# Weights cut one stage ahead, the last tile's sums on TensorE, and masked maxima over paired keys

## The chip, the cores and the metric

The kernel runs on one core of a Trainium2 chip. The metric is the device time of one execution in microseconds. A core has TensorE (PE, with its weight loads PEld beside it), VectorE (DVE), ScalarE (ACT) and GpSimd (POOL); SyncE (SP) issues all DMAs of the part told of here. The engines meet at semaphores only.

## The reference, cut to what matters

Two layers of a decoder, 512 tokens of width 512, with a context of 8192 tokens. Layer 0 is cross attention, a windowed convolution and a ternary feed-forward network (FFN); layer 1 is causally masked cross attention, self attention and a gated FFN. The change touches the end of layer 0 and all of layer 1:

```python
# layer 1, cross attention: 16 heads of 32, 512 queries; the causal mask hides every context key after the query's index
q = (layernorm(x) @ Wq.T + bq)            # k, v from the context, with Wk, bk, Wv, bv
scores = q @ k.T / sqrt(32) + triu(-inf, k=1)
x = x + (softmax(scores) @ v) @ Wo.T + bo
# self attention: the same without a mask, ternary weights times a scale
# gated FFN: hidden 1536, int32 weights / 127
h = silu(layernorm(x) @ wg.T) * (layernorm(x) @ wu.T)
x = x + h @ wd.T
```

Because of the mask, queries 128t to 128t+127 (tile t, of four) see keys 0 to 128(t+1)-1 at most, so of the 8192 context keys only the first 512 count here.

## The kernel before, in words

Each stage is a function that writes one instruction stream per engine; the order inside a stream is as written, and a stage begins on an engine when its stream is through with the stage before and the semaphores of `done` (or of `prepared`, `room_free`, `probs_free`) have come. A matrix product in full precision is three products in fp32r of parts: high times high, low times high, high times low (`split_product`, line 41 in the trace). So every operand has to be cut: ACT copies it to an fp32r tile (high part), and DVE or POOL subtracts that from the raw one (low part).

`ternary_ffn` (names `tf_`, lines 1303 to 1507) is the last stage of the first block. Its first product is over when `h_full` is 16; then DVE scales the hidden tiles (L1455, L1460), ACT rounds them to bf16 (L1380), PE multiplies (L1497) and DVE adds to `x` (L1463). A barrier of all engines parts the two blocks.

`attention_layer` runs twice, as `xc` (cross, causal) and `sa` (self). Its first half:
- SP loads the raw weights (L1601), then, in `xc`, the keys `k_hi` (L1614), the values (L1616) and the stacked keys `ks` (L1619, 12 DMAs). In `xc` the wait for `w_in` (L1611) stands ahead of the keys.
- DVE normalises x, PE transposes it (L1799), ACT and DVE cut it into `side` (L1675, L1716). In `xc` ACT cuts the high part of Wq (L1666), POOL and DVE half of the low part each (L1637, L1711). PE projects the queries (48 matmuls of line 41), ACT and DVE cut them (L1686, L1689, L1722), and SP stacks them into `qs` (L1627, 12 DMAs).
- The maxima: for each of 4 groups and 4 query tiles there are two "pairs" n, each of two heads that lie in two of the eight PSUM banks; three pairs of banks (`MX_SLOTS`) go round. PE multiplies queries and keys (L1834, 32 rows of the array for each head), and DVE takes each head's row maximum with the mask added (L1765, a custom instruction; `hidden` holds the mask). PE may fill a slot again once DVE has read it (`max_read`). In `xc` a head's instruction runs over all 128(t+1) keys seen. In `sa` 256 keys are paired with the other 256: PE also computes q(a-b), ACT takes the Relu (L1931), and DVE adds it to q b (L1770), since max(qa, qb) = qb + relu(q(a-b)); the key differences are made by POOL.
- After half of the groups and after all, PE transposes the maxima (L1845) and DVE makes the subtrahends (L1777 to L1781), which SP puts into rows of `qs` (L1900).

Its second half starts on each engine with `prepared`, which counts among others all 24 stacking DMAs. SP loads Wo and its bias (L1893, L1894), ACT and POOL cut it (L1935, L1922). Then for each of 16 units (group g, key tile t): PE scores (L2059, with the mask by L2062 in `xc`) into a ring of six banks, ACT exponentials (L1947) into `probs` (five buffers), DVE sums over units (L1995, L1997, L2001), PE weighs the values (L2085), and after each group `add_up` sums over partitions with a matrix of ones (L2074). The sums of the first three groups are taken by DVE (`take_sums`, L1976), go by DMA through DRAM, are inverted, and come back spread (L1904 to L1911, L1980, L1985); those of the last group are inverted in place (L2018). Then PE projects outward in the order of groups 0, 1, 3, 2, each as its `at_lo` comes (L2012, L2025, L2028, L2032), and DVE adds to x (L2037, L2040).

`gated_ffn` (names `gu_`, then `gd_`): six pieces of 512 hidden columns, gate and up in turn. After `done` SP loads a piece (L2171), ACT and DVE cut it (L2186, L2220), and piece 0 is cut between the square root and the cutting of the tokens (L2193, L2226); PE projects with 48 matmuls a piece.

## Time and profile before

| | us |
|---|---|
| time, median of 3 runs (lowest, highest) | 1659.45 (1654.93, 1659.52) |
| the profiled execution's own time | 1659.42 |
| its span, first to last instruction | 1657.6 |
| `ternary_ffn` ends, barrier, `xc` begins | 1298.1, 1300.1 |
| `xc` ends, `sa` begins | 1410.0 |
| `sa` ends, `gated_ffn` begins | 1530.9 |

Busy shares of the span: PE 93%, DVE 79%, ACT 69%, POOL 15%. The first 1170 us are the first cross attention and the convolution. All times below are microseconds from the span's start. In a row of the timeline, a bracket gives the idle time of that engine before the instruction and what ended it. Matmul ends are modelled, so two matmuls close together can overlap in the records.

### The profile page before, as it was taken

Reading aid. Unit: us, or ns where it says so; the run is one execution under the profiler, and the core shown is the slowest. Engines: PE = TensorE matmul, PEld = TensorE weight load, DVE = VectorE, ACT = ScalarE, POOL = GpSimd, SP = SyncE. Lnnn points to the kernel's source line nnn. Section 1 sums busy time; section 2 is a strip of 40 time slices with the busy share of each in tenths; the row PEclk is TensorE's granted clock in tenths of the full one; section 3 lists DMA queues with packets and bytes.
Section 4 is the critical chain, followed back from the end, with each engine's and each line's share of the span. In section 5 each row is a group of like instructions: output and inputs, shape, how many; then the busy total and the mean of one; then the engine's idle time right before and its main releaser. Section 6 shows DMA issues by size and latency. Waiting matters only on the chain. (4 is left out here: it accounts for less than half of the span.)

```text
span 1657.6 us, 23873 instructions
## 1 busy us (share of the span) xinstructions
PE 1545.4 (93%) x8206; PEld 899.1 (54%) x8208; DVE 1311.3 (79%) x3147; ACT 1145.8 (69%) x2158; POOL 252.4 (15%) x269
## 2 busy tenths in 40 slices
PE   7999999999999999999999999998966669888898
PEld 6666666666666644444444444446554435644776
DVE  4777777777777699999999999997878586598442
ACT  4666666666666699999999999974866326575431
POOL 6224322422333400000000000001000210410000
PEclk9999999999999999999999999997987759979899
DMA  7543424243434675755555555516100551540320
GB/s 214 167 141 114 153 102 153 104 151 117 139 128 152 183 175 128 176 129 125 127 125 127 128 128 138 138 34 218 71 2 0 143 126 47 135 109 26 132 93 26
DMA packets 111622, 199.84 MB, mean 121 GB/s; under 512 B 11881, under 2 KB 18057, under 8 KB 110990
## 3 DMA queue, kind: packets, MB, share of 16 engines
q1 hardware_dynamic: 111502, 198.32, 42.6%
q8 instruction: 66, 1.08, 0.3%
q14 instruction: 54, 0.44, 0.1%
HBM read 130.80 MB, written 54.71 MB: 112 GB/s over the span
## 5 line engine op out<-in xcount | busy, mean ns | idle before, releaser
L638 ACT ACTIVATE mix_probs<-l0x_bank 128x512 f32<-128x512 f32 x1024 | 508.7, 628 | 26.0 <-PE l0x_bank L709 26.0
L414 DVE CUSTOM_DVE_ANT_0 cm_above<-l0x_bank,cm_above 128x256 f32<-128x256 f32 x1024 | 372.8, 420 | 115.0 <-ACT cm_above L348 115.0
L670 DVE TENSOR_TENSOR mix_psums<-mix_psums,mix_probs 128x2048 f32<-128x2048 f32 x192 | 440.0, 2292 | 20.7 <-ACT mix_probs L638 1.3
L348 ACT ACTIVATE cm_above<-l0x_bank 128x512 f32<-128x512 f32 x512 | 279.4, 601 | 113.7 <-PE l0x_bank L459 113.6
L709 PE MATMUL l0x_bank<-l0x_qs,mix_ks 98*128 98x512 f32 x1024 | 280.1, 415 | 0.0
L709 PEld LDWEIGHTS l0x_bank<-l0x_qs,mix_ks 98*128 98x128 f32 x1024 | 182.6, 188 | 164.5 <-ACT mix_probs L638 82.4
L734 PE MATMUL l0x_bank<-mix_probs,mix_v 128*32 128x512 f32 x2048 | 246.9, 600 | 0.0
L41 PE MATMUL l0x_bank<-cm_ctx,cm_wk 128*128 128x512 f32 x816 | 223.9, 411 | 0.2 <-POOL cm_ctx L271 0.2
L41 PE MATMUL l0x_bank<-cm_wv,cm_ctx 128*128 128x512 f32 x816 | 223.9, 411 | 0.0
L41 PEld LDWEIGHTS l0x_bank<-cm_ctx,cm_wk 128*128 128x128 f32 x816 | 143.1, 188 | 56.7 <-issue 31.7
L41 PEld LDWEIGHTS l0x_bank<-cm_wv,cm_ctx 128*128 128x128 f32 x816 | 143.4, 188 | 55.7 <-issue 31.1
L459 PE MATMUL l0x_bank<-cm_k_cut,cm_q_hi 32*128 32x512 f32 x1024 | 133.3, 494 | 0.3 <-DVE l0x_mxc L414 0.3
L734 PEld LDWEIGHTS l0x_bank<-mix_probs,mix_v 128*32 128x32 f32 x2048 | 56.9, 109 | 119.6 <-issue 104.9
L459 PEld LDWEIGHTS l0x_bank<-cm_k_cut,cm_q_hi 32*128 32x128 f32 x1024 | 52.8, 182 | 93.3 <-issue 86.2
L391 POOL CAST cm_ctx<-cm_ctx_raw 128x512 fp32r<-128x512 f32 x64 | 39.2, 612 | 326.7 <-DMA cm_ctx_raw<-ctxT 326.5
L414 DVE DVE_READ_ACCUMULATOR2_ANT l0x_mxc<- 128x1 f32 x1024 | 85.0, 83 | 0.0
L1009 POOL MEMSET dw_padded<- 32x275 f32 x1 | 0.3, 317 | 550.6 <-DVE top_L L797 550.6
L393 POOL TENSOR_TENSOR cm_ctx<-cm_ctx_raw,cm_ctx 128x512 fp32r<-128x512 f32 x64 | 82.5, 1290 | 5.1
L667 DVE TENSOR_TENSOR mix_psums<-mix_probs 128x2048 f32<-128x2048 f32 x32 | 73.2, 2287 | 10.9 <-ACT mix_probs L638 10.8
L378 ACT COPY cm_v<-l0x_bank 128x512 f32<-128x512 f32 x68 | 39.9, 586 | 42.1 <-PE l0x_bank L41 42.1
L360 ACT CAST cm_k_cut<-l0x_bank 128x512 fp32r<-128x512 f32 x64 | 37.5, 586 | 39.0 <-PE l0x_bank L41 39.0
L429 DVE TENSOR_TENSOR cm_k_cut<-l0x_bank,cm_k_cut 128x512 fp32r<-128x512 f32 x64 | 43.9, 686 | 8.6 <-ACT cm_k_cut L360 8.6
(360 smaller groups left out, 1718.5 us busy)
## 6 DMA issues: line engine op xcount, KB each, us to landing
mix_ks<-ctx_keys SPq DMA_DIRECT2D x192, 256.0 KB, 4.5
ctx_keys<-cm_k_cut SPq DMA_DIRECT2D x34, 1024.0 KB, 4.4
cm_ctx_raw<-ctxT SPq DMA_DIRECT2D x34, 512.0 KB, 6.6
ctx_values<-cm_v SPq DMA_DIRECT2D x17, 1024.0 KB, 5.2
mix_v<-ctx_values SPq DMA_DIRECT2D x64, 256.0 KB, 2.7
w_raw<-L_ffn_w SPq DMA_DIRECT2D x8, 1024.0 KB, 9.6
at_ks<-ctx_keys SPq DMA_DIRECT2D x12, 256.0 KB, 9.9
gu_raw<-L_ffn_w_gate SPq DMA_DIRECT2D x3, 1024.0 KB, 5.2
```

The source lines that it names most:

```text
L41: ins = pe.matmul(out, w(k), x(k), start=start and n == 0, stop=stop and n == 3 * steps - 1)
L348: nc.scalar.activation(above[n % MX_SLOTS][:], bank[:, b:b + 2, HALF:], ACT.Relu).then_inc(max_cut, 1)
L378: nc.scalar.copy(v[c % 2][:, :, t, :], bank[:, 6 + t % 2, :].rearrange("p (g d) -> p g d", g=KT)).then_inc(v_n, 1)
L393: nc.gpsimd.tensor_tensor(b[1][:, k, :], raw_k, f32(b[0][:, k, :]), ALU.subtract).then_inc(cut_lo, 1)
L414: nc.vector.tensor_tensor_reduce(out=rest, in0=bank[:, b + j, 0:HALF], in1=rest, scale=1.0, scalar=-FAR, op0=ALU.add, op1=ALU.max, accum_o ...
L429: nc.vector.tensor_tensor(k_cut[c % 2][1][:, m, :], bank[:, 6 + m % 2, :], f32(k_cut[c % 2][0][:, m, 0:CHUNK]), ALU.subtract).then_inc(k_l ...
L459: ins = nc.tensor.matmul(bank[:, b + j % 2, :], q_hi[part, g, P * t:P * t + P], k_cut[c % 2][0][part, g, HALF:], start=True, stop=True)
L638: nc.scalar.activation(probs[n % NPROBS][:, j, t, :], bank[:, i % RING, :], ACT.Exp, scale=SCALE).then_inc(ring_read, 1)
L667: nc.vector.tensor_tensor(total[:], p[:, :, 0, :], p[:, :, 1, :], ALU.add).then_inc(tile_added, 2)
L670: nc.vector.tensor_tensor(total[:], total[:], p[:, :, t, :], ALU.add).then_inc(tile_added, 1)
L709: nc.tensor.matmul(bank[:, i % RING, :], ks[n % NKV][0:KROWS, j, t * P:(t + 1) * P], qs[0:KROWS, n // CHUNKS, j, :], start=True, stop=True ...
L734: ins = nc.tensor.matmul(bank[DH * j:DH * j + DH, pv, :], v[n % NKV][:, t, DH * j:DH * j + DH], probs[n % NPROBS][:, j, t, :], start=(c == ...
```

## The change

In `ternary_ffn` SP also loads Wq of the next stage into `normed` once the transposes are through; ACT cuts the high part ahead of its rounding (L1380), DVE the low part behind its last L1460 and ahead of L1463. They lie in `w1.q`, whose weights are through by then. `w1` now lives on to the end of `sa`, and `qs` of both attentions is a view of it. `xc` no longer loads or cuts Wq, and its SP stream does not wait before the keys.

```diff
+            sp.wait_ge(small_in, 32)
+            sp.wait_ge(turned, KT)
+            sp.dma_start(next_raw[:], rows(I["L1_xattn_Wq"])).then_inc(small_in, 16)
...
-            act.wait_ge(made, 1)
+            act.wait_ge(small_in, 48)
+            act.wait_ge(h_full, HT)
+            for k in range(KT):
+                nc.scalar.copy(next_w[0][:, k, :], next_raw[:, k, :]).then_inc(next_hi, 1)
...
+            for k in range(KT):
+                dve.wait_ge(next_hi, k + 1)
+                nc.vector.tensor_tensor(next_w[1][:, k, :], next_raw[:, k, :], f32(next_w[0][:, k, :]), ALU.subtract).then_inc(next_lo, 1)
```

The masked maxima of `xc` pair the first 64t keys of tile t with the next 64t. POOL makes three tiles of key differences, PE computes keys 64t to 128t+127 and, as a second matmul for each head, the differences; ACT writes the Relu of both heads into `over`, next to a copy of the mask, and DVE's instruction runs over 64t+128 columns.

```diff
+PAIRED = [P // 2 * t for t in range(KT)]
...
+                    for t in range(1, KT):
+                        nc.gpsimd.tensor_tensor(k_hi[:, :, DIFF_AT[t]:DIFF_AT[t] + PAIRED[t]], f32(k_hi[:, :, 0:PAIRED[t]]),
+                                                f32(k_hi[:, :, PAIRED[t]:2 * PAIRED[t]]), ALU.subtract).then_inc(k_diff, 1)
...
-                                seen = keys_seen(t)
+                                seen = PAIRED[t] + P
...
-                                nc.vector.tensor_tensor_reduce(out=above[j][:, 0:seen], in0=bank[:, b + j, 0:seen], in1=hidden[:, TOK - seen:],
+                                nc.vector.tensor_tensor_reduce(out=above[j][:, 0:seen], in0=bank[:, b + j, 0:seen],
+                                                               in1=over[:, n % MX_SLOTS, j, MOST_PAIRED - PAIRED[t]:],
...
+                        for cols in pieces:
+                            end = start + cols.stop - cols.start
+                            for j in (2 * h, 2 * h + 1):
+                                part = slice(DH * j, DH * j + DH)
+                                ins = nc.tensor.matmul(bank[:, b + j % 2, start:end], q_hi[part, g, P * t:P * t + P], k_hi[part, g, cols],
+                                                       start=True, stop=True)
+                            start = end
...
+            if cfg.causal:
+                act.wait_ge(made, MADE)
+                for n in range(2 * NQ):
+                    b, pair = 2 * (n % MX_SLOTS), PAIRED[QUADS_SEEN[n // 2][1]]
+                    if pair:
+                        act.wait_ge(max_full, n + 1)
+                        nc.scalar.activation(over[:, n % MX_SLOTS, :, MOST_PAIRED - pair:MOST_PAIRED], bank[:, b:b + 2, P + pair:P + 2 * pair],
+                                             ACT.Relu).then_inc(max_cut, 1)
```

In both attentions the last unit is no longer added by DVE: PE adds it with four more matmuls of ones. The sums of the third group are taken by ACT instead of DVE.

```diff
+            act.wait_ge(sum_full, FIRST_GROUPS)
+            act.wait_ge(sums_stored, 16 * (FIRST_GROUPS - 1))
+            nc.scalar.copy(sums_room, bank[:, SUMS, :]).then_inc(sums_read, 1)
...
-                else:
+                elif u < len(UNITS_L) - 1:
...
+                if g == LAST_GROUP:
+                    u = len(UNITS_L) - 1
+                    q0 = first_query(UNITS_L[u][1])
+                    pe.wait_ge(ring_read, HPG * (u + 1))
+                    for j in range(HPG):
+                        ins = nc.tensor.matmul(bank[DH * j:DH * j + DH, SUMS, q0:], keep["ones"][:, 0:DH], probs[u % NB][:, j, q0:],
+                                               start=False, stop=True)
```

In `gated_ffn` the first two pieces are loaded after `probs_free` instead of `done`; ACT cuts piece 0 ahead of `done`, by way of an f32 copy `first`, and POOL subtracts. The raw tiles lie where the probabilities were.

```diff
-                after(sp, done)
+                after(sp, keep["probs_free"])
...
+                after(act, keep["probs_free"])
+                act.wait_ge(w_in, 16)
+                for k in range(KT):
+                    nc.scalar.copy(first[:, k, :], raw[0][:, k, :]).then_inc(first_n, 1)
+                    act.wait_ge(first_n, k + 1)
+                    nc.scalar.copy(w[0][0][:, k, :], first[:, k, :]).then_inc(w_hi, 1)
+                after(act, done)
```

## Rows read from the trace of the kernel before

**Rows 1.** The page, granted clock, 40 slices of 41.4 us.
```profile
PEclk9999999999999999999999999997987759979899
```

**Rows 2.** The chain that ended last: start, us, what; start of `xc`.
```profile
1300.09 6.38 DMA xc_room<-L_xattn_Wq
...
1308.18 2.60 DVE xcp_w L1711 x2
...
1313.32 14.07 PE xc_bank L41 x48
```

**Rows 3.** The timeline: transposes of `xc`, transposes of `sa`, first projection of `sa`.
```profile
1304.17 3.67 PE L1799 MATMUL xc_bank<-top_ident,top_O 128*128 128x128 f32 x16 [8.14 <-DVE top_O L113]
...
1414.46 3.65 PE L1799 MATMUL sa_bank<-top_ident,top_O 128*128 128x128 f32 x16 [5.17 <-DVE top_O L113]
...
1419.60 5.61 PE L41 MATMUL sa_bank<-sap_side,sap_w 128*128 128x512 f32 x23 [1.49 <-DVE sap_side L1716]
```

**Rows 4.** Groups by shape, 1300 to 1415: busy us, mean ns, idle before.
```profile
L1765 DVE CUSTOM_DVE_ANT_0 xc_room<-xc_bank,xc_hidden 128x512 f32<-128x512 f32 x16 | 10.1, 686 | 0.0
L1834 PEld LDWEIGHTS xc_bank<-xcp_k_hi,xc_q_hi 32*128 32x128 f32 x64 | 8.3, 261 | 19.4 <-DVE xc_mx L1765 11.0 <-issue 8.2
L1765 DVE CUSTOM_DVE_ANT_0 xc_room<-xc_bank,xc_hidden 128x384 f32<-128x384 f32 x16 | 8.0, 553 | 0.7 <-PE xc_bank L1834 0.5 <-issue 0.2
L1947 ACT ACTIVATE xc_probs<-xc_bank 128x384 f32<-128x384 f32 x16 | 7.0, 532 | 0.2
L1765 DVE CUSTOM_DVE_ANT_0 xc_room<-xc_bank,xc_hidden 128x256 f32<-128x256 f32 x16 | 5.8, 420 | 0.0
L1765 DVE CUSTOM_DVE_ANT_0 xc_room<-xc_bank,xc_hidden 128x128 f32<-128x128 f32 x16 | 3.8, 287 | 0.0
L1711 DVE TENSOR_TENSOR xcp_w<-xc_room,xcp_w 128x512 fp32r<-128x512 f32 x2 | 2.6, 1338 | 2.7 <-ACT xcp_w L1666 2.7
```

**Rows 5.** The timeline: the first and the last of 64 maxima of `xc`.
```profile
1329.39 0.28 DVE L1765 CUSTOM_DVE_ANT_0 xc_room<-xc_bank,xc_hidden 128x128 f32<-128x128 f32 x1
...
1357.98 0.69 DVE L1765 CUSTOM_DVE_ANT_0 xc_room<-xc_bank,xc_hidden 128x512 f32<-128x512 f32 x1
```

**Rows 6.** The maxima of `sa`, groups by shape, 1466.5 to 1474.1.
```profile
L1834 PE MATMUL sa_bank<-sap_k_hi,sa_q_hi 32*128 32x512 f32 x14 | 5.2, 784 | 1.8 <-DVE sa_mx L1770 1.8
L1931 ACT ACTIVATE sa_room<-sa_bank 128x512 f32<-128x512 f32 x8 | 4.8, 597 | 3.1 <-PE sa_bank L1834 3.0
```

**Rows 7.** The timeline: Wo of `xc` is loaded and cut, then exponentials.
```profile
1347.38 0.41 SPq L1893 DMA_DIRECT2D xc_probs<-L_xattn_Wo  x1
...
1353.87 2.18 ACT L1935 CAST xc_wo<-xc_probs 128x512 fp32r<-128x512 f32 x4 [25.12 <-DMA xc_room<-L_xattn_bo]
...
1360.51 7.72 ACT L1947 ACTIVATE xc_probs<-xc_bank 128x512 f32<-128x512 f32 x16 [3.16 <-PE xc_bank L2062]
```

**Rows 8.** One window: busy us of PE, PEld, DVE, ACT, POOL; clock, DMA share, GB/s.
```profile
1358.70:1370.00 11.30, 11.17 (x48) 7.12 (x52) 8.24 (x11) 6.89 (x16) 0.91 (x1) 0.50 0.01 3
```

**Rows 9.** The timeline: the end of `ternary_ffn` on ACT and DVE.
```profile
1278.28 0.72 ACT L1380 ACTIVATE tf_hq<-tf_h,tf_unmagic 128x512 bf16<-128x512 f32 x1 [9.45 <-DVE tf_h L1460]
...
1295.41 2.73 DVE L1463 SCALAR_TENSOR_TENSOR top_x<-tf_ps_b,tf_q,top_x 128x512 f32<-128x512 f32 x4 [4.76 <-PE tf_ps_b L1497]
```

**Rows 10.** The timeline: the end of `sa`'s last group.
```profile
1513.50 2.28 DVE L2001 TENSOR_TENSOR top_O<-top_O,sa_probs 128x2048 f32<-128x2048 f32 x1
...
1515.83 1.07 PE L2074 MATMUL sa_bank<-top_O,top_ones 128*32 128x512 f32 x8 [2.21 <-DVE top_O L2001]
...
1517.13 0.77 PE L41 MATMUL sa_bank<-sa_wo,sa_q_hi 128*128 128x512 f32 x1 [0.23 <-DVE sa_q_lo L2012]
...
1518.60 1.71 SPq L1911 DMA_DIRECT2D sa_mx<-sa_inverses  x4
```

**Rows 11.** The timeline: the start of `gated_ffn`.
```profile
1535.31 3.65 PE L2249 MATMUL gu_ps_t<-top_ident,gu_normed 128*128 128x128 f32 x16 [5.22 <-DVE gu_normed L113]
...
1541.75 14.20 PE L41 MATMUL gu_ps_g<-gu_xt,gu_w 128*128 128x512 f32 x48 [2.79 <-DVE gu_xt L2226]
```

More of the change, by code:

```diff
@@ L1518 @@
 NB = 5
+PAIRED = [P // 2 * t for t in range(KT)]
+DIFF_AT = [TOK + sum(PAIRED[:t]) for t in range(KT)]
+MOST_PAIRED = PAIRED[-1]
 def attention_layer(nc, I, keep, cfg):
@@ L1535, in attention_layer, with cuts_until @@
     first_query = (lambda t: P * t) if cfg.causal else (lambda t: 0)
-    keys_seen = (lambda t: P * (t + 1)) if cfg.causal else (lambda t: TOK)
+    def cuts_until(n):
+        return sum(not cfg.causal or PAIRED[QUADS_SEEN[i // 2][1]] > 0 for i in range(n + 1))
     with ExitStack() as stack:
@@ L1585, in attention_layer @@
             TURNED = 0 if cfg.cross else KT
-            weight = (lambda i: w[i % 2]) if cfg.cross else (lambda i: w[(i + 1) % 2])
+            ready = [qs[:, i, :, :] for i in range(2)]
+            weight = (lambda i: ready) if cfg.cross else (lambda i: w[(i + 1) % 2])
+            CUT = 0 if cfg.cross else NW
             room_free, probs_free = keep.get("room_free"), keep.get("probs_free")
-            BY_POOL = KT // 2 if cfg.cross else KT
             def turns(t):
@@ L1600, in _ @@
                         sp.wait_ge(w_lo, KT * i)
-                    sp.dma_start(raw[:], rows(I[cfg.w[names[i]]])).then_inc(w_in, 16)
+                    if not cfg.cross:
+                        sp.dma_start(raw[:], rows(I[cfg.w[names[i]]])).then_inc(w_in, 16)
                     if i == 0:
@@ L1695, in _ @@
                 root()
-                if cfg.cross:
-                    weights(0)
                 tokens()
@@ L1744, in _ @@
                     nc.vector.tensor_copy(ident_b, ident[:]).then_inc(made, 1)
+                    nc.vector.tensor_copy(over[:, :, :, MOST_PAIRED:].rearrange("p i j c -> p (i j) c"),
+                                          hidden[:, TOK - P:].unsqueeze(1).to_broadcast([P, 2 * MX_SLOTS, P])).then_inc(made, 1)
+                    dve.wait_ge(made, MADE)
                 cut_low("q", q_hi, q_lo)
@@ L1803, in _ @@
                 for i, name in enumerate(names):
-                    pe.wait_ge(w_lo, KT * (i + 1))
+                    if not cfg.cross:
+                        pe.wait_ge(w_lo, KT * (i + 1))
                     pe.wait_ge(side_lo, KT)
@@ L1822, in maxima @@
                             pe.wait_ge(keys_in, 16)
-                    if not cfg.causal:
+                    if cfg.causal:
+                        pe.wait_ge(k_diff, KT - 1)
+                        pieces = [slice(PAIRED[t], 2 * PAIRED[t] + P), slice(DIFF_AT[t], DIFF_AT[t] + PAIRED[t])][0:1 + (t > 0)]
+                    else:
                         pe.wait_ge(k_diff, g + 1)
-                    cols = slice(0, keys_seen(t)) if cfg.causal else slice(HALF, HALF + TOK)
-                    width = cols.stop - cols.start
+                        pieces = [slice(HALF, HALF + TOK)]
                     for h in range(2):
@@ L2174, in _ @@
                 sp.dma_start(down_raw[:], rows(I["L1_ffn_w_down"])).then_inc(down_in, 16)
+            @block.gpsimd
+            def _(pool):
+                after(pool, keep["probs_free"])
+                for k in range(KT):
+                    pool.wait_ge(w_hi, k + 1)
+                    nc.gpsimd.tensor_tensor(w[0][1][:, k, :], first[:, k, :], f32(w[0][0][:, k, :]), ALU.subtract).then_inc(first_lo, 1)
             @block.scalar
             def _(act):
-                after(act, done)
                 def weights(i):
@@ L2318, in build @@
         keep["x"] = top.sb("x", [P, KT, D], F32)
+        between = ExitStack()
         with ExitStack() as inner:
```

92 lines of the change are left out of this document (53 added, 39 removed).

## The prediction

> **What bounds the kernel now.** I read the clock line first, then the chain of waits, the groups by shape, and the timeline at each seam. Outside the first block's two long loops, which the change leaves alone, the chain from 1300 us on changes hands often: this is latency work, and what a change is worth is read at the instruction that ends each wait. The clock line [rows 1] falls to 5 tenths, that is 1.2 of 2.4 GHz, in the slice of 1326 to 1367, the maxima of the cross attention and its first scores: PE has little to do there. Four places matter.
>
> Start of the cross attention: the chain is the transfer of Wq, its cutting and the cutting of the tokens, and PE projects from 1313.32 [rows 2]. Its transposes had begun at 1304.17 [rows 3]; everything after that waits for the weights.
>
> The maxima: from 1329.39 to 1357.98+0.69 = 1358.67, 29.3 us, on DVE [rows 5]. The 64 instructions have means of 287, 420, 553 and 686 ns for 128 to 512 columns, almost without idle time before them [rows 4]. In the timeline the next one starts 0.07 us before the record of the last ends, so their pitches are 0.215, 0.35, 0.48 and 0.615: 16 of each make 26.6 us. The other 2.7 us are the first half's subtrahends on the same engine (1.8) and hand-overs.
>
> End of the self attention: PE is idle 2.21 us until DVE has added the last unit, and 0.23 before the outward projection at 1517.13 [rows 10].
>
> Start of the gated network: the transposes begin at 1535.31, the projection at 1541.75 [rows 11], because piece 0 is cut between them.
>
> **The change part by part.** The sum is made against the profiled execution, 1659.42 us (span 1657.6 and 1.8 around it); the median of the three runs is the same, 1659.45.
>
> 1. Wq one stage ahead. What it takes from the cross attention is read from the self attention, where weights are there in time: transposes at 1414.46, projection at 1419.60, 5.14 apart [rows 3]. 1304.17+5.14 = 1309.31 instead of 1313.32: **-4.0 us**. It adds in the ternary network four ACT copies of about 0.55 (2.18 for four [rows 7]) ahead of the first rounding, where ACT has been idle 9.45 us, and four DVE subtractions of 0.6 to 0.7, at most 2.8, in the 4.76 us in which DVE waits for PE [rows 9]. Both are covered, at nothing. The transfer is issued near 1232, 36 us ahead of its use, and 6.4 us long. Were the cover gone, the copies would cost 2.2 and the subtractions 2.8. SP of the cross attention issues its keys about 5 us earlier, at 1301.5; they and the values have landed before 1312. POOL's new differences (1536 columns, and it needs 1.26 us for 512: 3.8 us) start with the keys near 1307 and are through before 1313; the first maxima are not before 1323. DVE's copies of the mask lie ahead of the first cut of the queries and fit into its waits for PE. All this moves the whole rest of the stage by 4.0, the stacking transfers too.
>
> 2. Paired keys. DVE's columns become 128, 192, 256 and 320, with pitches 0.215, 0.28, 0.35 and 0.415 on the line of the four means [rows 4]: 16 of each are 20.2, that is 6.4 less. That is one end. But a pair of three of the four tiles now passes PE, ACT and DVE through three slots, as in the self attention. There PE's 784 and ACT's 597 ns [rows 6], DVE's 2 x 0.345 and four hand-overs of together 0.25 make a round of 2.32, a third of it 0.77, and DVE's 20 maxima from 1466.6 to 1474.3 are indeed 0.77 apart by pair where DVE alone needs 0.69. For the cross attention, the same columns go through PE in all, but in two pieces, with a second weight load of 261 ns [rows 4]. The trace doesn't show whether the load hides under the first piece. If it does, rounds are below DVE's time and cost nothing; if it lies bare, the largest tile makes 0.73+0.26+0.53 (ACT for 384 columns [rows 4])+0.83+0.25 = 2.60, a third 0.87 against 0.83, the middle one 0.74 against 0.70, the smallest 0.64 against 0.56: 0.16 in all for each of 8 rounds, 1.3 us. A load bare twice would cost about 3. I take the single bare load, **-5.0 us**, with ends at -6.4 and -3: in the self attention the rounds are as long as the sum of their parts, and nothing there hides.
>
> A rule of the Trainium skill speaks against this part: in "TensorE: Matmul & The Clock Gate", LDWEIGHTS, the time goes by columns and not by rows, so a load for 32 rows costs as much as one for 128. By that, the trace agrees (261 ns for 32 rows [rows 4]; 230 for 128 rows in the projection of the same stage). By its figure, columns over 1.2 GHz, 48 extra loads are an estimated 5.1 us if all lay bare; hidden they are nothing. With all of them bare the maxima would still gain 1.3 us.
>
> 3. What is late next. The exponentials wait for Wo: SP issues it when the last stacking transfer has landed, 1347.38, ACT cuts from 1353.87, 2.18 us, then loads its table (1.28); the first exponential is at 1360.51, and ACT waited 3.16 for it [rows 7]. With parts 1 and 2 the maxima end near 1349.7 and the first scores would be ready near 1351.5; Wo moves by 4.0 only, and ACT is ready near 1353.3. So ACT is 1.9 us late. PE fills its six banks meanwhile at 0.67 and 0.56 us a score, since it is at its lower level (clock 0.50 [rows 8]), and ACT, whose 16 exponentials need 6.3 us against PE's 8, catches up. I put **+0.4 us** (0 to 2). A faster part 2 would be given back here, nearly in full: what ends this wait is the DMA queue.
>
> 4. The last unit's sums on PE. In the self attention DVE loses 2.28 [rows 10] and the 0.6 of taking the third group's sums. Then the second group's scaling can start when its spread transfer lands, near 1513.1, and its low part is ready at 1514.5. PE is through with the values at 1513.6, adds up without waiting (1.07) and four more matmuls (another 0.9): 1515.6, and goes on outward at once, 1.5 before 1517.13. The 12 matmuls of group 0 ran until 1520.3 at the lower level in part, after the idle 2.2; without that gap they may take 2.8. Then group 1 waits for DVE's inversions, which begin 0.45 earlier because ACT took the sums: its low part is at 1519.1, and 36 matmuls of 0.233 end at 1527.5, against 1530.1. So -2.6 if PE stays at the upper level, about -0.9 if not (group 0 until 1520.7, then the rest); I take **-2.3 us**. In the cross attention the last unit is 128 columns wide, PE's gap was 0.26, and group 0 is released by a transfer: 0.
>
> 5. Piece 0 ahead of the gated network. SP can load only behind the four spread transfers of the self attention [rows 10], from 1520; with 5.2 to 6.4 us the piece is there at 1525 to 1526. Eight dependent ACT copies of about 0.65 end at 1530.3 to 1531.5; the square root on the same engine is wanted 3.3 after 1528.3, at 1531.6. Just covered; each us later is a us lost. What goes is the cutting between transposes and projection: 1535.31+5.14 = 1540.45 instead of 1541.75 [rows 3, 11]: **-1.3 us** (0 to -1.5).
>
> On POOL's subtractions the skill speaks too: "SBUF — State Buffer", Who interferes with whom, has DVE and GpSimd lock a port pair against each other where DVE has two SBUF inputs or a two-port mode. The row of L1711, 1338 ns beside POOL's half [rows 4], agrees. By the rule one of POOL's subtractions of piece 0, still running, would hold up DVE's normalising by up to 1.3, and part 5 would be worth nothing: 1648.5.
>
> Sum: -4.0 -5.0 +0.4 -2.3 -1.3 = -12.2, so 1659.4-12.2 = **1647.2 us**.
>
> **The rivals.**
> - The round through three slots replaces DVE as the bound. For it: PE at its lower level and one more load and matmul a head. Against it: the columns are the same, and the load rows leave gaps. If the maxima gain nothing, 1659.4-4.0-2.3-1.3 = 1651.8. This needs a round about 0.8 us longer than DVE's three, more than two bare loads.
> - The transfers hold the stage. If the stacking of the queries does not move (because the keys' 3 MB still run), Wo is cut when it was and the first exponential comes at 1357.3, 5.8 late; six banks and the faster ACT take up some 2 of it, so the penalty is 3.8 instead of 0.4: 1650.6. For it: the queue runs at some 200 GB/s for 40 us. Against it: 1 MB less to carry here, and the keys begin 5 us earlier.
> - **Slower:** the clock does not come back in the scores. It is low from 1337 to 1368 [rows 1, 8], and the next 32 us run at the upper level. ACT being late puts PE's first gaps exactly there. Weighing two units takes 2.83 at the lower level and 1.64 at the upper, a score 0.67 and 0.36: a factor near 1.8 on 31 us of PE, +24 if it never came back, 1671. It would decide the sign from about half of these units on. Against it: the maxima become denser on PE, 112 matmuls in 24 us instead of 64 in 29.
> - It doesn't do what it says: the projection is held by something else, or the new copies run into the rounding. Then parts 1 and 5 fall away: 1652.5.
>
> **How the numbers follow.** Forecast 0.62; slots 0.13; transfers 0.12; no early weights 0.08; clock 0.05. Low end: part 2 in full (-1.4), no lateness (-0.4) and some 2 us of PE at the upper level in the first scores, 1643. High end: past the rivals at 1651.8 and 1652.5, with two small losses together, 1655. A difference under 0.3%, 5 us, can't be told from none. Two rivals together leave less than 5 us: 0.07 for the same. Slower 0.05, faster 0.88.
>
> **What would show it.** The first projection of the cross attention 9.2 us after the barrier instead of 13.2; 64 maxima in 24 to 25 us with idle time before them put down to ACT; a first exponential released by ACT's own table and not by PE; no idle of 2.2 ahead of L2074 in the self attention; 5.1 us from transposes to projection in the gated network, and 9.45 and 4.76 of idle in the ternary network partly filled with its end unmoved. Wrong: a barrier later than 1300.1, or maxima above 27 us.

## The result, and the profile after

The changed kernel takes 1642.42 us, median of four runs (1640.03 to 1644.39), against 1659.44 for the kernel before on the same chip: a ratio of 0.9903, 95% interval 0.9881 to 0.9926, 17.0 us less. The prediction was 1647.2, with a range from 1643 to 1655. The median lies 0.6 us under the low end, and the ratio times 1659.45 gives 1643.4, just inside it. So the sign and the order of the size are right. How much more the change brought than the 12.2 forecast depends on the runs: 4.8 us by these, but three of the four times of the kernel before lie at 1659.4 to 1659.5, near the top of what that kernel takes. Over twelve later runs its median is 1655.2, and the changed kernel's in the same series 1640.7. That is 14.5 us less, 2.3 more than forecast. The profiled execution took 1640.03 (span 1637.9), 19.4 less than that of the kernel before.

The clock line of the page after has its lowest slice (1310 to 1351) in the maxima of the cross attention and its first scores again, as in [rows 1], at 6 tenths and not 5:

```profile
PEclk9999999999999999999999999999988769979899
```

Then the start of the cross attention, in the chain that ended last (start, us, what). It answers to [rows 2]: no transfer of Wq and no VectorE subtraction of weights is left in it. The transposes begin 4.0 us after the first statistics, and the projection 5.1 after the transposes, as it did in the self attention before [rows 3].

```profile
1294.00 2.47 DVE xcp_st L101 x4
...
1298.04 3.69 PE xc_bank L1833 x16
...
1303.12 12.87 PE xc_bank L41 x48
```

The maxima, in the groups by shape of 1294 to 1398 (busy us, mean ns, idle before). The means of 128 and 256 columns are those of [rows 4], 192 and 320 lie on the same line, and two of the four groups now wait for ScalarE. The weight loads are 112 instead of 64, at 282 ns.

```profile
L1875 PEld LDWEIGHTS xc_bank<-xcp_k_hi,xc_q_hi 32*128 32x128 f32 x112 | 12.3, 282 | 12.6 <-DVE xc_mx L1798 8.0 <-issue 4.1
...
L1798 DVE CUSTOM_DVE_ANT_0 xc_room<-xc_bank,xc_k_lo 128x320 f32<-128x320 f32 x16 | 6.9, 487 | 0.2
...
L1798 DVE CUSTOM_DVE_ANT_0 xc_room<-xc_bank,xc_k_lo 128x256 f32<-128x256 f32 x16 | 5.9, 421 | 1.1 <-ACT xc_k_lo L1974 0.9 <-issue 0.2
...
L1798 DVE CUSTOM_DVE_ANT_0 xc_room<-xc_bank,xc_k_lo 128x192 f32<-128x192 f32 x16 | 4.8, 354 | 1.0 <-ACT xc_k_lo L1974 0.8 <-issue 0.2
...
L1798 DVE CUSTOM_DVE_ANT_0 xc_room<-xc_bank,xc_k_lo 128x128 f32<-128x128 f32 x16 | 3.8, 287 | 0.0
```

Next the timeline of ScalarE, which answers to [rows 7]. The first exponential comes right behind ScalarE's own table and no longer waits for TensorE:

```profile
1343.01 2.18 ACT L1985 CAST xc_wo<-xc_probs 128x512 fp32r<-128x512 f32 x4 [0.98 <-DMA xc_room<-L_xattn_bo]
1345.21 1.28 ACT L1997 ACT_TABLE_LOAD   x1
1346.50 1.08 ACT L1997 ACTIVATE xc_probs<-xc_bank 128x512 f32<-128x512 f32 x2
```

The end of the self attention, in the timeline, answers to [rows 10]. The wait of 2.21 us ahead of the sums is gone, and the first outward product follows them. But then TensorE stands idle for 2.30 us, since VectorE has waited 3.60 us for a transfer of 8 KB. It brings the folded sums of the third group, that is its sums read back from DRAM as 128 x 16 (below, such a transfer is called a read). The reciprocals of the last group are queued behind it:

```profile
1498.09 1.04 PE L2128 MATMUL sa_bank<-top_O,top_ones 128*32 128x512 f32 x8
...
1498.95 1.04 PE L2135 MATMUL sa_bank<-sa_probs,top_ones 128*32 128x512 f32 x8
1499.26 0.34 SPq L1948 DMA_DIRECT2D sa_folded<-sa_sums  x1
1499.92 0.50 PE L41 MATMUL sa_bank<-sa_wo,sa_q_hi 128*128 128x512 f32 x1
...
1502.61 0.25 DVE L2033 RECIPROCAL sa_folded<-sa_folded 128x16 f32<-128x16 f32 x1 [3.60 <-DMA sa_folded<-sa_sums]
1502.78 1.71 DVE L2071 RECIPROCAL top_L<-sa_bank 128x128 f32<-128x128 f32 x2
...
1505.28 0.50 PE L41 MATMUL sa_bank<-sa_wo,sa_q_hi 128*128 128x512 f32 x1 [2.30 <-DVE sa_q_lo L2078]
```

The ternary network's end answers to [rows 9], the gated network's start to [rows 11]. VectorE's idle time fell from 4.76 to 2.37 us, by the new subtractions. From transposes to projection it is 5.05 us instead of 6.44:

```profile
1284.43 2.49 DVE L1472 TENSOR_TENSOR w_q<-tf_normed,w_q 128x512 fp32r<-128x512 f32 x4
1289.29 2.73 DVE L1475 SCALAR_TENSOR_TENSOR top_x<-tf_ps_b,tf_q,top_x 128x512 f32<-128x512 f32 x4 [2.37 <-PE tf_ps_b L1510]
...
1519.16 3.65 PE L2328 MATMUL gu_ps_t<-top_ident,gu_normed 128*128 128x128 f32 x16 [5.22 <-DVE gu_normed L113]
1524.21 3.35 PE L41 MATMUL gu_ps_g<-gu_xt,gu_w 128*128 128x512 f32 x7 [1.40 <-DVE gu_xt L2305]
```

Since whole times of one kernel spread over several us, each stretch is read for itself. The table is made from the starts of instructions in five timelines (us; the last kernel, the changed one with 96 redundant waits in TensorE's program, is explained below):

| | before | before, again | after | after, again | 96 waits | predicted step |
|---|---|---|---|---|---|---|
| first statistics of `xc` | 1300.1 | 1295.2 | 1294.0 | 1294.2 | 1294.5 | 0 |
| to its first projection | 13.2 | 13.0 | 9.1 | 9.1 | 9.1 | -4.0 |
| to the first maximum | 16.1 | 16.2 | 14.9 | 14.9 | 14.9 | 0 |
| to the last maximum | 28.6 | 28.6 | 24.5 | 24.5 | 24.5 | -5.0 |
| to the first exponential | 2.5 | 2.5 | 4.0 | 3.3 | 4.2 | +1.9 |
| to the last exponential | 32.5 | 32.5 | 30.5 | 31.2 | 30.3 | -1.5 |
| to the first statistics of `sa` | 17.3 | 17.2 | 16.6 | 16.5 | 16.6 | 0 |
| `sa`, to its first exponential | 66.7 | 66.6 | 67.2 | 67.3 | 66.6 | 0 |
| to its last exponential | 34.8 | 34.8 | 35.7 | 35.8 | 34.9 | 0 |
| to the first statistics of `gu` | 19.4 | 19.4 | 18.5 | 16.8 | 17.0 | -2.3 |
| to its first projection | 10.6 | 10.8 | 9.2 | 9.4 | 9.2 | -1.3 |
| to the last hidden tile | 70.3 | 70.3 | 68.4 | 66.7 | 68.3 | 0 |
| to the last sum | 38.2 | 38.2 | 38.2 | 38.1 | 38.1 | 0 |

### The profile page after: what moved, and what is told of

Its sections match the earlier page's. It is cut to its first block and busy times, and to the rows that moved or that the text cites. A ratio compares the mean times of both kernels' runs of the same rounds, so it can differ in the third digit from the quotient of the medians.

```text
span 1637.9 us, 24039 instructions
## 1 busy us (share of the span) xinstructions
PE 1536.0 (94%) x8272; PEld 896.8 (55%) x8272; DVE 1305.4 (80%) x3141; ACT 1157.9 (71%) x2188; POOL 259.6 (16%) x274
## 5 line engine op out<-in xcount | busy, mean ns | idle before, releaser
L638 ACT ACTIVATE mix_probs<-l0x_bank 128x512 f32<-128x512 f32 x1024 | 508.6, 626 | 24.5 <-PE l0x_bank L709 24.5
L670 DVE TENSOR_TENSOR mix_psums<-mix_psums,mix_probs 128x2048 f32<-128x2048 f32 x192 | 440.1, 2292 | 20.5 <-ACT mix_probs L638 0.9
L41 PEld LDWEIGHTS l0x_bank<-cm_wv,cm_ctx 128*128 128x128 f32 x816 | 143.3, 188 | 55.9 <-issue 31.2
```

The lines of the kernel that those rows point to most:

```text
L41: ins = pe.matmul(out, w(k), x(k), start=start and n == 0, stop=stop and n == 3 * steps - 1)
L638: nc.scalar.activation(probs[n % NPROBS][:, j, t, :], bank[:, i % RING, :], ACT.Exp, scale=SCALE).then_inc(ring_read, 1)
L670: nc.vector.tensor_tensor(total[:], total[:], p[:, :, t, :], ALU.add).then_inc(tile_added, 1)
```

## The experiments

**The two kernels again.** Neither is edited.

> The changed kernel once more, nothing edited. Between the two profiles the code that is the same in both (all up to the cross attention's first statistics) took 1300.1 us before and 1294.0 after, with TensorE at its lower clock for 75 us before and 55 us after. Theory clock: those stretches fall otherwise from execution to execution, so this profile puts the cross attention's start anywhere from 1292 to 1300, and with it the time between 1640 and 1648. Rival placement: the change moved addresses and code, and the 6 us belong to it; then the start is within 0.5 us of 1294.0 again. For the self attention: theory fetch says that the two reads of the folded sums that took 2.5 and 3.4 us (1.7 and 1.6 before) met instruction fetches of 16 KB; with the same code the fetches fall at the same places of the work, so the two reads are slow again (2.2 us or more, 3.0 or more). Rival chance: both are at 1.6 to 1.8 and the stage from its first statistics to the gated feed-forward's takes 119.0 to 119.8 rather than 121.4.

> The kernel before, nothing edited, profiled again. In its first profile the cross attention began at 1300.1 us, with 75 us of TensorE at the lower clock ahead of that; nine profiles of the changed kernel and its variants had 1294.0 to 1298.5 with 48 to 65. Theory chance of the clock: this part of the code is the same, so this profile falls into 1294 to 1299 about as likely as at 1300, and its later stages take what they took (110.2 us for the cross attention, 120.9 for the self attention). Rival placement: the addresses and the layout of the code set it, and the start is at 1299.8 to 1300.4 again.

The changed kernel took 1640.69 us (six runs, 1636.35 to 1645.68; ratio 0.9908, 0.9892 to 0.9923), the kernel before 1655.34 (ratio to its own runs 0.9999, 0.9987 to 1.0011). The cross attention began at 1294.2 and 1295.2. So at least 4.9 of the 6.1 us by which the first two profiles differ ahead of the change were not the change's: the same code before gave 1300.1 and 1295.2. The 1.0 left between the second profiles is within what the profiles of this document scatter (1294.0 to 1300.1). Of the 4.9 us, 4.4 are one stretch of the convolution, where the same 114 matmuls ran at another clock. The rows are windows (stretch, us, busy us of PE, PEld, DVE, ACT and POOL, granted clock, DMA share, GB/s), first of the kernel before:

```profile
1135.40:1163.60 28.20, 27.48 (x114) 21.89 (x114) 20.11 (x35) 16.25 (x24) 4.96 (x4) 0.77 0.63 227
```

The same kernel in its second profile:

```profile
1134.90:1158.70 23.80, 23.11 (x114) 18.29 (x114) 19.88 (x35) 16.23 (x24) 4.98 (x4) 0.93 0.73 265
```

And the changed kernel:

```profile
1133.70:1157.50 23.80, 23.11 (x114) 18.29 (x114) 19.89 (x35) 16.26 (x24) 4.98 (x4) 0.93 0.73 265
```

Of the self attention's folded sums, the first read took 2.63 us again, the third 1.56 and not 3.35, and TensorE's gap was 0.51 instead of 2.30:

```profile
1501.11 0.25 DVE L2033 RECIPROCAL sa_folded<-sa_folded 128x16 f32<-128x16 f32 x1 [1.38 <-DMA sa_folded<-sa_sums]
...
1503.78 0.50 PE L41 MATMUL sa_bank<-sa_wo,sa_q_hi 128*128 128x512 f32 x1 [0.51 <-DVE sa_q_lo L2078]
```

Both my theory and its rival had one read wrong. (The 75 and 55 us at the lower clock in the expectations count the low stretch that reaches into the cross attention. Ahead of its first statistics it is 56.1 and 42.5 us, and 45.9 and 42.4 in the second profiles.)

**Placement alone.** All four parts are undone as in the diffs below, and the new layout of memory stays.

> The changed kernel with all four parts undone at once, while its placement in memory stays (the queries' stack on top of the first ternary weights, the reserved room, the wider tiles, the room of the weights freed later). Theory parts: placement brings nothing, and the time is that of the kernel before within 2 us, so the four parts carry the whole gain. Rival placement: part of the gain stays, the cross attention begins at 1294 to 1296, and the time is 4 us or more under that of the kernel before.

1653.72 us, ratio 0.9989 (0.9976 to 1.0002). Its cross attention takes 108.3 us against 110.1, and TensorE's clock was low for 17.1 us instead of 20.5 there. Placement has no effect that can be told from none (by the interval 4 us at most); the four parts carry the gain.

**Wq in the cross attention.**

```diff
-            sp.dma_start(next_raw[:], rows(I["L1_xattn_Wq"])).then_inc(small_in, 16)
...
-            weight = (lambda i: ready) if cfg.cross else (lambda i: w[(i + 1) % 2])
-            CUT = 0 if cfg.cross else NW
+            weight = (lambda i: w[i % 2]) if cfg.cross else (lambda i: w[(i + 1) % 2])
+            CUT = NW
```

> The changed kernel with Wq loaded and cut in the cross attention as before; the other parts stay. Theory: 13.2 us from the stage's first statistics to the first projection instead of 9.1, and nothing that follows makes it up, so +4.0 us, with the kernel's prefix unchanged. Rival: GpSimd's share of the low parts now stands in front of the differences of the keys, and the maxima begin later as well: 5.5 us or more. Second rival: with the early copies gone the feed-forward's end gets shorter by 0.5 us or more, and the loss is 3.5 or less.

1643.35 us, ratio 0.9924 (0.9911 to 0.9936), 2.7 above the changed kernel in the same series. In its profile the stage takes 105.1 us instead of 99.5: 3.8 more until the first projection, 1.3 from there to the first maximum, the rest later. The ternary network's end is not shorter (24.0 us from its last transposes to the cross attention in both). So the stage loses what the first rival said, 5.6 us. The time loses less, and with runs that spread over 5 and 9 us the times can't settle how much. The rival's reason, GpSimd's differences, doesn't hold: the kernel before has no differences of keys, and its stretch is as long (16.1). What differs is the clock, 0.81 in this kernel, 0.82 before and 0.90 after. Windows from the first projection to the first maximum, of this kernel:

```profile
1307.20:1323.40 16.20, 14.64 (x56) 11.40 (x56) 10.63 (x13) 5.42 (x9) 9.29 (x3) 0.81 1.01 213
```

Of the kernel before:

```profile
1313.30:1329.40 16.10, 14.48 (x54) 11.19 (x54) 6.36 (x13) 5.23 (x8) 4.46 (x1) 0.82 1.06 218
```

Of the changed kernel:

```profile
1303.10:1318.00 14.90, 13.31 (x56) 10.42 (x56) 10.32 (x14) 5.42 (x9) 9.54 (x3) 0.90 1.07 223
```

**Maxima over all keys.**

```diff
-                    pool.wait_ge(normed_n, NORM_ALL)
-                    pool.wait_ge(keys_in, 16)
-                    for t in range(1, KT):
-                        nc.gpsimd.tensor_tensor(k_hi[:, :, DIFF_AT[t]:DIFF_AT[t] + PAIRED[t]], f32(k_hi[:, :, 0:PAIRED[t]]),
-                                                f32(k_hi[:, :, PAIRED[t]:2 * PAIRED[t]]), ALU.subtract).then_inc(k_diff, 1)
...
-                                seen = PAIRED[t] + P
+                                seen = P * (t + 1)
```

> The changed kernel with the cross attention's maxima over all keys as before: no differences of keys by GpSimd, no positive parts by ScalarE. Theory (the columns set it): the maxima take 28.6 us from the first to the last, as before, instead of 24.5, and the stage is longer by 4 to 5 us, since the first exponential then waits on the scores and not on ScalarE's casts of Wo. Rival (cover): the casts of Wo and the table come late anyway, and most of the gain of the maxima is lost there: the stage is longer by 2.5 us or less. Expected against the changed kernel: +4.5 us.

1650.55 us, ratio 0.9970 (0.9959 to 0.9981), and the stage took 110.2 us: 10.8 more, over twice what the theory has. The maxima were as expected (28.3). The other 5 us came ahead of them, in a place that the edit wasn't meant to touch. With the differences I had taken out GpSimd's wait for the normalising, so its fill of 1.0 began at once. The timeline of this kernel:

```profile
1297.47 6.92 POOL L1681 MEMSET at_ks<- 32x8192 f32 x1
1298.86 0.36 DVE L105 BATCH_NORM_AGGREGATE xcp_mv<-xcp_st 128x2 f32<-128x6 f32 x4
1299.26 5.16 DVE L107 TENSOR_SCALAR xcp_root<-xcp_mv 128x4 f32<-128x4 f32 x1
1304.45 0.20 ACT L1698 ACTIVATE xcp_root<-xcp_root 128x4 f32<-128x4 f32 x1 [6.73 <-DVE xcp_root L107]
```

The statistics on VectorE ran beside the fill undisturbed, the tensor_scalar of 4 columns (0.17 us in the changed kernel) did not end until the fill had.

```diff
+                    pool.wait_ge(normed_n, NORM_ALL)
+                    pool.wait_ge(keys_in, 16)
+                    pool.wait_ge(projected, 1)
                     nc.gpsimd.memset(f32(ks[3 * DH:P, :, :, :]), 1.0).then_inc(ones_n, 1)
```

> The changed kernel with the cross attention's maxima over all keys, as in the run before with that edit, but GpSimd now waits for the normalising, for the keys and for the first projected tile ahead of its fill of 1.0. In the run without that wait the fill (6.92 us) began 1.0 us into the stage, and a VectorE instruction of 0.17 us on 128 x 4 elements took 5.16 us until the fill ended. Theory: the fill shut VectorE out, and that made 5.0 of the 10.8 us that the stage lost; with the wait the first projection comes 9.1 us into the stage again, the maxima take 28.3, and the stage is 5 us longer than with pairs. Rival: something else of that edit held VectorE; then the projection still comes at 13 or later.

1645.74 us, ratio 0.9942 (0.9928 to 0.9956). The projection comes 8.9 us into the stage, the maxima take 28.3, the stage 104.1. So the fill had cost 4.8 by the medians, and the pairs are worth 4.6 by the stage. Of that, 3.8 are in the maxima. The rest is a sum of things that need not be the pairs': the way to the first maximum was 0.9 shorter here (the projection had the upper clock for longer, 11.5 us instead of 12.9), from the last maximum to the last exponential it was 1.1 longer, and the end 0.6 longer. By the Trainium skill, "SBUF — State Buffer", Who interferes with whom, tensor_scalar can run in a mode with two ports, and whoever takes the pair that VectorE and GpSimd share blocks the other for the whole instruction; the trace agrees, 5.16 us for 4 columns.

**Sums on VectorE.**

```diff
-                elif u < len(UNITS_L) - 1:
+                else:
...
-                if read >= 0 and read % KT == 0 and read // KT < FIRST_GROUPS - 1:
+                if read >= 0 and read % KT == 0 and read // KT < FIRST_GROUPS:
```

> The changed kernel with the last unit's sums made as before (VectorE adds them, VectorE copies the third sums), in both attentions; the other parts stay. Theory of the prediction: the last sums on TensorE are worth 2.3 us in the self attention and something like 0.9 in the cross attention, so this kernel is slower than the changed one by 2 to 3.5 us, with 5.4 us from the last exponential to the first outward product in the self attention (3.5 with the sums on TensorE) and 19.4 from the last exponential to the next stage (18.6). Rival: the sums bring nothing, because the third group's inverse is the later event on VectorE: the time is within 1 us of the changed kernel, and the two reads of the folded sums decide which is faster.

1641.61 us, ratio 0.9916 (0.9903 to 0.9928), 0.9 above the changed kernel. The time is in the rival's range, but the sums do bring something: in the cross attention the stage is 0.9 us longer, in the self attention 0.75. From the last exponential to the first outward product it is 5.2 us against 3.5, but to the next stage 18.0 against 16.8 only, not the 19.4 of before: here the 48 outward matmuls ran at the upper level throughout. The window of this kernel:

```profile
1503.75:1515.35 11.60, 11.54 (x48) 8.84 (x48) 8.70 (x19) 4.27 (x9) 0.00 (x0) 1.00 0.38 116
```

And of the kernel before:

```profile
1517.10:1529.90 12.80, 12.77 (x48) 10.13 (x48) 8.59 (x19) 3.20 (x7) 0.00 (x0) 0.87 0.06 21
```

So half of the 2.6 us that the changed kernel gains there is the sums, and the other half the clock. The sums are not needed for the clock: this kernel has the wait ahead of the sums, 2.04 us of idle TensorE, and stays at the upper level, where both profiles of before and the one with all four parts undone were low behind 2.21 to 2.82 us. Which of the parts brings it is left open.

**First piece in the gated network.**

```diff
-                after(sp, keep["probs_free"])
+                after(sp, done)
```

> The changed kernel with the first piece of the gate weights loaded and cut in the gated feed-forward as before. Theory of the prediction: 10.6 us from the first statistics to the first projection instead of 9.3, so +1.3 us, and the pieces after it unchanged. Rival: the early piece also moved all other pieces forward in the queue, and the products between run with fewer waits; then the stretch from the first projection to the last hidden tile (66.7 to 68.4 us in the two profiles, 70.3 before) is longer by 1 to 2 us as well, and the kernel loses 3.

1644.36 us, ratio 0.9935 (0.9914 to 0.9957). 10.7 us to the first projection, against 9.2 and 9.4; the stretch behind it 68.0, between the 66.7 and 68.4 of the changed kernel. The profile has the theory's 1.3, and no more. The median is 3.7 above that of the changed kernel, but these six runs spread over 12 us, 1640.24 to 1652.19, and can't settle it.

**Where the fetches fall.** In the changed kernel the packets of TensorE's instruction queue, 16 KB each, began in the self attention at 1481.3 and 1500.1, where the two slow reads were (issued at 1481.36 and 1499.26). One edit moves the code alone:

```diff
+            for _ in range(192):
+                pe.wait_ge(h_full, HT)
             pe.wait_ge(most_n, HT // PAIR)
```

> The changed kernel with 192 redundant waits in TensorE's program, at the place in the ternary network where TensorE waits for 9 us. They do no work and only move what follows by 192 instructions in its code. TensorE's instructions come in pieces of 256 (16 KB), so the fetches fall 64 instructions later in the work, near 1486 and 1505 instead of 1481.3 and 1500.1. Theory fetch: no fetch lies in a read of the folded sums any more; all three reads of the self attention take 1.5 to 1.75 us, against 2.53, 1.64 and 3.35 in the first profile, and the stage takes 118.9 us rather than 119.8 to 121.4. Rival: it is not the fetch but the load of something else on the queue at those places of the work; then the first read takes 2.2 or more again. The waits themselves cost nothing in the ternary network in either case, or at most 1 us.

> The changed kernel with 96 redundant waits in the ternary network's TensorE program. The run with 192 showed that two waits make one instruction: the fetches moved by 96 instructions, all six reads of the folded sums but one were clear and took 1.54 to 1.84 us (one 1.97), and the 96 instructions took 10.3 us, 1.2 more than TensorE has there. 48 fit into the wait. Theory fetch: the fetches lie 48 instructions earlier in the work, near 84 and 104 us after the self attention's first statistics, between the reads (87.8 to 89.4, 97.5 to 99.1, 105.8 to 107.4): three reads of 1.5 to 1.85, a self attention of 119.0 to 119.8, and nothing lost in the ternary network (9.5 us from its last product to the transposes). Rival: one of them is slow all the same.

192 waits: 1643.37 us, ratio 0.9922 (0.9910 to 0.9935). The trace has them as 96 instructions of two waits, so the fetches moved otherwise than I had reckoned, to 78.9 and 102.0 us after the stage's first statistics, clear of the reads all the same. The reads took 1.72, 1.84 and 1.55 us, the stage 119.8. But TensorE's wait in the ternary network grew from 9.19 to 10.39 us. 96 waits: **1638.02 us**, ratio 0.9894 (0.9877 to 0.9911), the lowest of all, though its interval overlaps that of the changed kernel. Reads of 1.72, 1.68 and 1.55, a self attention of 118.4 us, 2.4 less than before, and nothing lost in the ternary network.

Over all 14 profiles, six reads in each, but without the third read of each stage in the two kernels of the next edit, which delays VectorE's use of it: time from the issue of a read to VectorE's use of it, against the fetch's place. A read's own packets come from 0.94 us after its issue on.

```
a 16 KB fetch begins before the read's last packet and ends 0.88 us or more after the issue:  9 reads, 2.09 to 3.35 us
none does:                                                                                    71 reads, 1.53 to 1.97 us
```

Three of the 71 also had a fetch running, but it ended 0.22, 0.53 and 0.68 us after the issue: they took 1.70, 1.84 and 1.88. The bound of 0.88 is read off these same reads.

The reads are not the only transfers that this meets. VectorE's inverses go back to DRAM by a store of 8 KB, and SyncE issues their spreading 1.42 to 1.44 us after the store in 70 cases of 84. In twelve with a fetch beside the store it was 2.07 to 2.61 us, once 3.24; in the other two a fetch ended 0.4 and 0.6 us after the store's issue, and it was 1.50 and 1.67. In both profiles of the kernel before that was the second store of the cross attention, and there TensorE waited at the outward projection for the scaling by the spread inverses:

```profile
1396.06 0.69 DVE L1985 TENSOR_TENSOR xc_k_lo<-xc_nm,xc_k_lo 128x512 f32<-128x512 f32 x1 [0.90 <-DMA xc_nm<-xc_inverses]
...
1397.50 0.47 PE L41 MATMUL xc_bank<-xc_wo,xc_q_hi 128*128 128x512 f32 x1 [1.22 <-DVE xc_q_lo L2012]
```

Nor did the 96 waits clear everything: in their self attention a fetch fell on the spreading itself, and TensorE waited 0.84 us ahead of the outward projection.

**Reciprocals first.**

```diff
-            invert(2)
             dve.wait_ge(sum_full, GROUPS)
             dve.wait_ge(pv_read, GROUPS)
             for t in range(KT + 1):
+                if t == 2:
+                    invert(2)
```

> The changed kernel with one order changed on VectorE, in both attentions: it takes the first two reciprocals of the last group before it waits for the folded sums of the third group, and not after. In the second profile of the changed kernel TensorE stood idle 0.51 us between the outward products of groups 0 and 1, in the first 2.30, both times behind VectorE's wait for that read (1.56 and 3.35 us). Theory: VectorE's queue sets that gap; with the order changed the gap is 0, the time from the last exponential to the next stage is 16.2 us whatever the read takes (16.75 and 18.55 in the two profiles), and the kernel gains 0.5 to 2.3 us. Rival: the third group's scaling now comes 0.8 us later and TensorE waits for that instead at the end of the outward products: no gain, 16.7 or more.

> The run with 96 redundant waits and, on VectorE, the first two reciprocals ahead of the wait for the third folded sums. With a fetch in that read the order alone had gained 1.1 us (17.32 us from the last exponential to the next stage, against 18.55 and 18.39), and TensorE then waited 1.06 us for the third group's scaling. Theory: without a fetch in the read the gap of 0.51 us between groups 0 and 1 goes and nothing replaces it: 16.3 us instead of 16.75. Rival: the third group's scaling, 0.8 us later, takes the gap's place: 16.7 or more, and the reorder is worth something only where a fetch hits.

1643.42 us (ratio 0.9920, 0.9905 to 0.9934), and with the 96 waits 1641.57 (0.9918, 0.9900 to 0.9935). From the last exponential to the next stage 17.3 us in both, against 16.8 and 17.0 without it: the rival. The gap between groups 0 and 1 is gone, and another of 1.06 in the first and 0.80 in the second stands ahead of the third group, whose scaling is now late:

```profile
1513.34 0.50 PE L41 MATMUL sa_bank<-sa_wo,sa_q_hi 128*128 128x512 f32 x1 [0.80 <-DVE sa_q_lo L2088]
```

The premise of the second expectation was false. I had taken the 3.22 us from issue to use in the first of these runs for a fetch; they are VectorE's own reciprocals, which now stand ahead. The order loses 0.3 to 0.6 us without a fetch in the read, and would still win about 1.2 over the 18.5 with one. It is not why these two kernels are slower than the one with 96 waits alone, though: their self attention up to its first exponential took 70.9 and 69.3 us instead of 66.6, with the first low stretch of the clock there 13.7 and 10.2 us long instead of 6.8. Two kernels without this edit (without Wq one stage ahead, with 192 waits) had 10.2 there as well, and nothing here shows what sets its length.

## Why the prediction was right, and where it was not

- Part 1, -4.0: measured -4.1 and -3.9 at the first projection. The two covers in the ternary network held: ScalarE's idle time before the rounding fell from 9.45 to 7.38, VectorE's from 4.76 to 2.37, and the last sums kept their place. Mis-sized: the term for what follows, 0 in the prediction, was -1.2. Without the wait for weights TensorE's clock was low for 13.7 us instead of 20.5 in this part, and the projection went from 14.07 to 12.87. The early weights do this: the four profiles without them have 15.3 to 16.2 us from the projection to the first maximum, the ten with them 14.1 to 14.9.
- Part 2, -5.0: -4.1 from the first to the last maximum, -4.3 to the end of the last, as the prediction counted. The instructions themselves cost what was reckoned from the line of [rows 4]. The allowance of 1.3 us for the round through three slots was too small: the idle time ahead of the maxima is 0.2, 1.1 and 1.0 us in the groups above, together 2.3 against 0.7 before, mostly put down to ScalarE.
- Part 3, +0.4: the first exponential is 0.8 to 1.7 us later behind the maxima, and the exponentials take 1.3 to 2.2 less. Together that is -0.5 each time, where +0.4 was forecast: what ScalarE loses at the start the filled banks give back, and half a us more. The kernel over all keys (with the wait) shows the same from the other side: its first exponential is only 1.2 to 2.1 us later in the stage, though its last maximum is 2.9 later. But half a us is within what this stretch scatters. From the last maximum to the last exponential it is 34.5 us in six profiles with paired keys and 35.4 to 35.9 in three others with them (without Wq one stage ahead, with 192 waits, with the reciprocals first), against 35.0 and 35.1 before. In these three the low stretch of the clock reaches 12.1 to 13.2 us into the scores, and not 10.1. Parts 2 and 3 together were forecast at -4.6 and measured at -4.6. That is luck: one term was 0.9 too large, the other 0.9 too small.
- Part 4, -2.3 in the self attention and 0 in the cross attention: the end of that stage gave -2.6 where the third read was clear, and the stage -2.4 where both were (96 waits). About half of the -2.6 is the clock's, which the prediction tied to the idle time ahead of the sums; the kernel with the sums on VectorE had 2.04 us of it and the upper level. What failed is the step that left the reads of the folded sums as they were, at the 1.6 to 1.8 us of the trace of before, whatever the code around them. In the first profile after, two of three reads met a fetch; the first cost the exponentials 0.9, the third gave TensorE a gap of 2.30, and the stage was 0.6 longer than before. The cross attention's end, put at 0, is 0.6 to 0.8 us shorter in the table, but not by the sums alone: three kernels with the sums on TensorE (both over all keys, and the one with 192 waits) have 17.1 to 17.2 us there, as before. In these a fetch held the inverses' store or their spreading, as in both profiles of before, and TensorE waited 1.2 to 1.5 us. Without a fetch there, and with VectorE's order unchanged, the stretch is 17.35 with the sums on VectorE (one profile) and 16.4 to 16.7 with them on TensorE (five).
- Part 5, -1.3: -1.4 and -1.5 between the like profiles. ScalarE was through with the piece 1.9 us ahead of the square root, and GpSimd did not hold up the normalising.
- Outside the parts: the 288 matmuls of the gated network took 70.3, 68.4 and 66.7 us at clocks of 0.96, 0.97 and 1.00, -1.9 to -3.6 with no step of the prediction.

The sum by the second profiles of both kernels, with like starts: -10.5 in the cross attention (predicted -8.6), -1.0 in the self attention (-2.3), -1.5 and -3.6 in the gated network (-1.3 and 0), -1.0 ahead of it all and -0.4 at the end: -17.9 of span. The changed kernel's second profile is one of its fast runs, 1636.90, where the six have a median of 1640.69, so this overstates the gain. What goes beyond the forecast is mostly TensorE's clock: 1.2 in the projection, 2 to 3.6 in the gated network; against it stand the reads that met a fetch. So that the sum came near is in part luck too. The 1.2 is shown to hang on the early weights; for the gated network it stays open which edit brings it, as the kernels with one part undone had 66.7 to 69.5 us there, placement alone 69.2, and the kernel before 70.3 twice.

The rivals: the clock did come back; its low stretch over maxima and first scores lasts 34.1 us in both profiles of the changed kernel, 37.5 and 41.0 in those of before, and ends 10.1 us into the scores (10.7 and 10.9 before). The prediction had that stretch of the first profile from 1337 to 1368; the trace has 1332.7 to 1370.3, and the window of [rows 8] already runs to 1370.0 at 0.50. The slots took 0.7 us more than allowed, and not the whole gain. The transfers held nothing: Wo was issued 42.4 us into the stage, 47.3 before.

## What to carry to other kernels

In a kernel of many short waits, compare stretches between named instructions and not whole spans: here the unchanged first 1300 us alone moved by 5 us between two executions of one kernel. When a part is undone or moved, look what the waits around it were for; one wait of GpSimd's was worth as much as the whole saving of columns. And of a small transfer on the path, look at the instruction queue's packets beside it, and move the code by some redundant waits to see what it is worth.

## What the runs showed that was not expected

- An instruction fetch of 16 KB beside the packets of an 8 KB read makes 1.53 to 1.97 us into 2.09 to 3.35, and beside an 8 KB store 1.42 to 1.44 into 2.07 or more. Between two of them in the gated network's last products of before (1598.1 and 1633.0) lie 127 matmuls and as many weight loads. The Trainium skill, "Runtime: NRT & Kernel Launch", Instruction fetch mechanics, has pages of 16 KB and 256 instructions and calls their cost mostly hidden. The trace agrees on the size; the cost is not hidden where SyncE's small transfer is on the path, which paid up to 1.7 us.
- GpSimd's fill of 32 x 8192 held a VectorE tensor_scalar of 128 x 4 for 5.16 us, while statistics over 512 columns ran beside it at 0.68.
- Two redundant waits make one TensorE instruction of 0.107 us.
